# A selective scan: GpSimd makes the drive columns of a block ahead of its decay product

**Profile.** How to read it: one execution, slowest core, us unless ns; L and a number is a source line. 1 busy time by engine, 2 the same in 40 slices (tenths; PEclk the granted TensorE clock), 3 DMA queues, 4 the chain that set the end, 5 groups by cost and what they waited for, 6 DMA issues and landing times. The chain is left out here.

```text
span 7781.3 us, 257855 instructions
## 1 busy us (share of the span) xinstructions
PE 6299.6 (81%) x83510; PEld 3179.3 (41%) x83510; DVE 5930.1 (76%) x17280; ACT 4782.9 (61%) x15714; POOL 3413.3 (44%) x2161
## 2 busy tenths in 40 slices
PE   6777867888888888888888888887557888988887
PEld 3433434444444444444444444443544333333444
DVE  6867767888888888888888888887654655656776
ACT  3444535988988999888888988887112333332000
POOL 1321304555555555555555555554543222222555
PEclk7567575999999999999999999998778999999888
DMA  3433526666666666666666666666993000000000
GB/s 83 164 110 115 158 76 196 131 135 133 137 132 134 135 133 138 135 134 132 133 132 133 131 132 134 132 135 137 264 245 82 17 11 14 12 15 20 28 27 26
DMA packets 708074, 869.56 MB, mean 112 GB/s; under 512 B 149648, under 2 KB 583712, under 8 KB 682528
## 3 DMA queue, kind: packets, MB, share of 16 engines
q1 hardware_dynamic: 690464, 850.66, 47.4%
q10 hardware_dynamic: 17408, 16.78, 0.6%
HBM read 615.58 MB, written 251.66 MB: 111 GB/s over the span
## 5 line engine op out<-in xcount | busy, mean ns | idle before, releaser
L204 DVE TENSOR_TENSOR ss_state<-ss_decay,ss_state 128x172 f32<-128x172 f32 (+1 forms) x12288 | 3394.7, 336 | 562.1 <-ACT ss_hcopy L165 365.2
L240 PE MATMUL ss_state<-ss_drive,ss_bdiag 128*32 128x172 bf16 (+1 forms) x49152 | 2896.2, 257 | 658.8 <-DVE ss_state L204 495.5
L165 ACT ACTIVATE ss_hcopy<-ss_state 128x172 f32<-128x172 f32 x12285 | 3188.0, 313 | 176.3 <-DVE ss_state L204 100.6
L240 PEld LDWEIGHTS ss_state<-ss_drive,ss_bdiag 128*32 128x32 bf16 x49152 | 1317.3, 96 | 2359.2 <-DVE ss_state L204 1580.5
L146 POOL TENSOR_TENSOR ss_decay<-ss_delta,ss_neg_a 128x1024 f32<-128x1024 f32 x512 | 1211.1, 2365 | 1812.1 <-DMA ss_delta<-scratch_delta 1634.0
L228 PE MATMUL ss_y<-ss_hcopy,ss_cdiag 128*32 128x172 f32 (+1 forms) x24576 | 1532.8, 328 | 2.5 <-issue 2.5
L160 ACT ACTIVATE ss_decay<-ss_decay 128x256 f32<-128x256 f32 x2048 | 838.0, 409 | 262.5 <-POOL ss_decay L146 261.7
L132 POOL TENSOR_TENSOR ss_bdiag<-ss_bstream,ss_bmask 48x1024 bf16<-48x1024 bf16 x512 | 967.3, 1889 | 0.0
L379 POOL TENSOR_TENSOR pc_du<-pc_du,pc_dp 128x1024 f32<-128x1024 f32 x128 | 292.5, 2287 | 1024.7 <-ACT pc_dp L433 1024.7
L228 PEld LDWEIGHTS ss_y<-ss_hcopy,ss_cdiag 128*32 128x32 f32 x24576 | 623.1, 113 | 25.7 <-issue 2.8
L878 POOL TENSOR_TENSOR at_ev<-at_v,at_er 128x1024 f32<-128x1024 f32 x128 | 241.5, 1897 | 627.1 <-DVE at_er L934 309.4
(11 more groups left out here) (185 smaller groups left out, 6953.9 us busy)
## 6 DMA issues: line engine op xcount, KB each, us to landing
ss_delta<-scratch_delta SPq DMA_DIRECT2D x512, 512.0 KB, 10.3
scratch_drive<-pc_dp SPq DMA_DIRECT2D x128, 768.0 KB, 3.8
ss_drive<-scratch_drive SPq DMA_DIRECT2D x512, 192.0 KB
ss_drive<-scratch_drive SPq DMA_DIRECT2D x512, 128.0 KB
scratch_y<-ss_ysb SPq DMA_DIRECT2D x1024, 64.0 KB
ss_drive<-scratch_drive SPq DMA_DIRECT2D x512, 64.0 KB
md_ys<-scratch_y SPq DMA_DIRECT2D x128, 256.0 KB, 4.4
md_ys<-scratch_y SPq DMA_DIRECT2D x256, 128.0 KB, 3.9
```

Source lines behind the costliest of these rows:

```text
L165: act.activation(flat(hcopy[:,c,(s-1)%HRING,:],c),flat(state[c][(s-1)%2],c),ACT.Copy).then_inc(copied[c],1)
L204: op=dve.tensor_tensor(split(state[c][s%2],c),a,split(state[c][(s-1)%2],c),ALU.mult)
L240: op=pe.matmul(split(state[c][s%2][rows,:],c),bdiag[:,q,t].rearrange("p n g -> p (n g)")[:,rows],of_chunk(drive[:,q,t*DIRS*DH:(t+1)*DIRS*D ...
```

**Starting point.**

| what | value |
|---|---|
| median of 3 runs | 7790.65 us (7785.63 to 7802.62) |
| the profiled execution, its own time | 7783.06 us |
| its span | 7781.3 us |
| TensorE busy | 6299.6 us, 81% of the span |
| DVE busy | 5930.1 us, 76% |
| ScalarE busy | 4782.9 us, 61% |
| GpSimd busy | 3413.3 us, 44% |
| DMA, 4000 to 4800 us | 133 GB/s |
| mean granted clock of TensorE | 0.863 of full speed |

**Computes.**

```
def step(h, inp):
    u_i, d_i, b_i, c_i = inp
    dA = jnp.exp(d_i[..., None] * A)
    h = h * dA + (d_i * u_i)[..., None] * b_i[:, None, :]
    y = jnp.einsum('gdn,gn->gd', h, c_i)
    return (h, y)
```

**Change tried.** GpSimd's call that makes the drive columns of a block moves from behind the block's decay product to the place ahead of it. Nothing else is changed.

```diff
             def body(i, first):
                 for q in range(RING):
                     def steps(x): return x[:,q,:].rearrange("p (t d) -> p t d",d=DH)
+                    drive_columns(i,first,q)
                     wait(pool, decayed[-1], at(i,first,STEPS,(q-RING+1)*BLK))
                     pool.wait_ge(delta_in[q], i*16+16)
                     pool.tensor_tensor(steps(decay),steps(delta),neg_a[:,:].unsqueeze(1).broadcast_to((128,BLK,DH)),ALU.mult).then_inc(scaled,1)
-                    drive_columns(i,first,q)
                     if q%2==1: sum_columns(i,first,q//2)
             body(0,True)
             with pool.Fori(1,BODIES) as i: body(i,False)
```

**Outcome.** New time over old: 0.9521, so faster.

The changed kernel takes 7421.36 us (median of 4 runs, 7417.76 to 7425.99), the kernel before 7795.25 us beside it. The ratio is 0.9521, 95% interval 0.9505 to 0.9538: faster by about 374 us. The profiled span went from 7781.3 to 7416.0 us, and the scan has all of it: from the first state product to the last it took 4061.8 us before (1350.8 to 5412.6) and 3692.6 us after (1357.2 to 5049.8), 369.2 us less.

What follows compares the result with a forecast made beforehand. The prediction took DVE's idle time behind the copy of the state, 365.2 us, to bound the gain; less a little for crowding loads, about 350 us would go, giving 7440 us, range 7350 to 7590.

Steps and rivals of the forecast that it cites:

- The next loads leave 4 to 5 us earlier: SyncE at a body's end: last columns end near 4054.9 instead of 4059.66, outweighing ScalarE's 2.0 us mean stall per body.
- The 1.88 us of columns now ahead of each product: GpSimd, each block: columns add 1.88 us before the product, mostly held by its idle time of 2.05 to 5.96 us.
- The case on the other side: GpSimd, each body: deltas land early, columns delay the first product 1.9 us, about 8030 us; slower given chance 0.04.
- The gain is nearly all of the 365.2 us: DVE in the scan: its idle time ending with ScalarE's state copy bounds the gain, about 350 us of it won.
- A little is lost to loads that crowd one another: Loads in the scan: crowding takes a little off the 365.2 us, leaving a gain of about 350 us.
- DVE's own work then sets the pace: Scan after the change: DVE, taken as the busiest engine, limits the speed once its idle time is gone; no separate size.

**Why the prediction was right.**

**The main cause.** The B terms of a body (32 steps) have a single buffer. Before the change SyncE could not load a body's B terms, nor any of the delta and drive behind them, until the last drive columns of the body before were made, and these stood behind the last decay product and its wait for delta. SyncE stood 1824.9 us there, 14.4 us on average in 127 bodies; the next body's first decay product came late, ScalarE waited 261.7 us for decay products (226.7 of them, by its timeline, for that first one), and DVE and TensorE stood with it. After the change ScalarE's wait is 14.4 us. That this is the cause is shown from both sides. With only the last of a body's four blocks reordered the kernel took 7428.65 us, against 7421.36 for the whole change; with only the other three it took 7793.94, against 7791.32 before. With the old order and a second buffer for the B terms it took 7427.49. With the whole change, but SyncE held until the last product is made, it took 7563.47: part of the wait, and of its cost, is back.

**The next loads leave 4 to 5 us earlier, and that exceeds ScalarE's stall in most bodies.** Right in effect: ScalarE's wait for the product fell from 261.7 to 14.4 us. The amount was argued from one body. The prediction had the last columns run straight behind the ones before; they also wait for TensorE to be done with their buffer, a wait that came to 41.0 us over all columns. What the runs show is the loop's mean turn: 31.8 us before, 30.0 us with the new order but SyncE held until the last product, 28.8 us after. The first step of 1.8 us is read as the columns (1.887 us each); the second as the wait for delta and the product, as far as it still counts before the computation sets the pace.

**The 1.88 us of columns now ahead of each product are held by the product's idle time.** Right. With the first three blocks alone in the new order, where each of these columns only adds time ahead of its product, the kernel's time did not move: ratio 0.9996, interval 0.9987 to 1.0006. The case on the other side, 1.9 us more in every body and 8030 us, failed there: the columns even waited 245.5 us in all for their B terms, and GpSimd still stood idle 1498.8 us ahead of the decay products, 1209.2 of them for delta.

**The gain is nearly all of the 365.2 us for which DVE waits behind the copy of the state, about 350 us.** The sum came out close (374 us measured) and its make-up did not; that it came close is in part luck. Of the 365.2 us, 301.3 went; the 63.9 that stay are 381 small waits of 0.17 us on average. Most of the rest came from a term that was put at nothing: DVE's wait for TensorE's drive fell from 94.9 to 1.4 us. The 365.2 us were therefore not the bound that they were taken for. The trace of before shows where the added term came from. Windows around one stall (length, busy times, then granted clock, DMA share, GB/s):

```profile
core 0: us, PE busy (x) PEld busy (x) DVE busy (x) ACT busy (x) POOL busy (x), PEclk, DMA share, GB/s
...
4032.00:4035.00 3.00, 2.68 (x68) 1.34 (x64) 2.75 (x12) 2.20 (x9) 0.35 (x1) 1.00 0.74 150
4035.00:4038.00 3.00, 0.22 (x8) 0.00 (x0) 0.13 (x1) 0.97 (x4) 3.00 (x2) 0.77 0.68 247
4038.00:4041.00 3.00, 2.57 (x48) 1.46 (x52) 2.75 (x11) 2.62 (x12) 0.84 (x1) 0.50 1.00 161
4041.00:4044.00 3.00, 2.59 (x56) 1.34 (x48) 1.99 (x8) 2.38 (x10) 1.79 (x1) 0.59 0.96 163
4044.00:4047.00 3.00, 2.79 (x60) 1.29 (x61) 2.84 (x12) 2.93 (x13) 2.79 (x3) 1.00 1.02 160
```

and DVE's timeline there:

```profile
4037.87 0.82 DVE L204 TENSOR_TENSOR ss_state<-ss_decay,ss_state 128x172 f32<-128x172 f32 x3 [3.09 <-ACT ss_hcopy L165]
...
4039.83 1.14 DVE L204 TENSOR_TENSOR ss_state<-ss_decay,ss_state 128x172 f32<-128x172 f32 x4 [0.22 <-PE ss_state L240]
4041.34 1.13 DVE L204 TENSOR_TENSOR ss_state<-ss_decay,ss_state 128x172 f32<-128x172 f32 x4 [0.37 <-PE ss_state L240]
4042.83 0.34 DVE L204 TENSOR_TENSOR ss_state<-ss_decay,ss_state 128x168 f32<-128x168 f32 x1 [0.36 <-PE ss_state L240]
```

and TensorE's, with eight matmuls of the sum of y ahead of the stop and behind it:

```profile
4034.68 0.47 PE L228 MATMUL ss_y<-ss_hcopy,ss_cdiag 128*32 128x172 f32 x8
...
4038.26 0.82 PE L240 MATMUL ss_state<-ss_drive,ss_bdiag 128*32 128x172 bf16 x12 [3.05 <-DVE ss_state L204]
...
4040.35 0.79 PE L228 MATMUL ss_y<-ss_hcopy,ss_cdiag 128*32 128x172 f32 x8
```

The late product stops DVE for 3.09 us and TensorE with it. TensorE's granted clock then is 0.50, the 1.2 GHz level, where it was 1.00 (2.4 GHz) before the stop, eight matmuls of the same kind take 0.79 us there for 0.47 before, and until the clock is back at 1.00 DVE waits three times for TensorE, 0.95 us together. So a stall costs about a third more than its own length in this stretch, and over the scan the share is the same (93.5 us beside 301.3). After the change the granted clock is 1.00 from 2000 to 5000 us. Over the runs the two go together: at a granted clock of 0.93 in 2000 to 2800 us (before, and with only the first three blocks reordered) DVE waited 94.9 and 98.4 us for TensorE, at 0.98 (SyncE held until the last product) 36.7, at 1.00 (after) 1.4. That the clock makes these waits is read from this and from their place and time; no run changed the clock alone. The Trainium skill, in "TensorE: Matmul & The Clock Gate", Part 1, says that the array falls to 1.2 GHz when it has been idle and returns to 2.4 GHz after sustained work; the windows above, with 0.50 behind the stop of 3.05 us and 1.00 from 4044 us on, agree.

**A little is lost to loads that crowd one another.** Not seen. The deltas land sooner, not later: median 8.3 us after their issue, against 10.3. It is the small B-term load that slowed down, from 2.4 to 8.0 us. It lands in 2.4 to 2.5 us (median) in the kernels in which SyncE is held ahead of it for 12 us and more per body, and in 5.8 to 8.5 us in those in which it goes out close behind delta and drive loads; that they are the reason was not tried by itself. The Trainium skill, in "DMA: Bandwidth & Descriptors", section "Queues, rings and completion order", says that descriptors on a DMA engine are consumed in ring order, which fits. GpSimd waits for it 91.4 us in all and has room for that: with only the last of the four blocks reordered it does not wait for it at all, and that kernel is no faster (7428.65 us).

**DVE's own work then sets the pace.** Right that the computation does: SyncE now waits for it to free buffers. But DVE is not the busiest engine of the stage, as the prediction had it. ScalarE is, with 90% against DVE's 87% before and 97% against 95% after, and each still waits a little for the other (DVE 63.9 us in the scan, ScalarE 24.9). Which of the two sets the pace now is not shown.

**What to carry to other kernels.**

When an engine issues all loads in one order, a tile with a single buffer can hold back everything queued behind it, however small it is: here a 48 KB load that had to wait held the 512 KB ones. Look in the issuing queue's own waits for such a stop once per turn, follow what releases it, and take out of that chain whatever the release does not need, by order or by a second buffer; both were worth the same here (7421.36 and 7427.49 us). A stall of a loop that TensorE is part of can have a tail while TensorE's granted clock is low, so count the waits that follow a stall with it: here 93.5 us beside 301.3.

**What the runs showed of the hardware that was not expected.**

Before the change TensorE stood for 3.05 us behind a late decay product and then ran at a granted clock of 0.50 in 4038 to 4041 us and 0.59 in 4041 to 4044. In these two windows DVE waited 0.95 us for it, although TensorE is not the scan's busiest engine; over the scan DVE's waits for it were 94.9 us with the stalls and 1.4 us without. After the change the DMA engines carried 147 GB/s at a busy share of 0.76 in 2000 to 2800 us, where they had carried 135 GB/s at 0.64, and still landed the deltas sooner, though the data per step are the same. The loads of before came in bursts: with SyncE held their busy share was 0.18 in 4020 to 4026 us, and 1.00 in 4038 to 4041. That the bursts made the deltas land late fits these numbers but was not tried by itself.
